# A fused graph network on one core: two of VectorE's subtractions change places with their neighbours

## The diff under test

Two operations of VectorE's round move ahead of a neighbour; no instruction is added, removed or altered. The low part of alpha (`aT_low`) now precedes the output sum of the pair three rounds older (`finish`). The low part of s3 (`s3_low`) now precedes the moments and the guarded variance of a coming pair's first norm.

```diff
                 if nxt is not None and nxt >= ON_TENSOR:
                     turn_rows(nxt, kn)
+                if a is not None:
+                    aT_low(a, k)
                 if d is not None:
                     finish(d, kd)
-                if a is not None:
-                    aT_low(a, k)
                 if i == 1:
                     shift(0, 3, 3)
...
                     y1_sum(a, k)
                 if b is not None:
                     m_low(b)
+                if c is not None and not tail(i):
+                    s3_low(c)
                 if (n := late_moments(i)) is not None:
                     moments(0, n, n % ROUND, lambda: None)
                     guard_variance(0, n, n % ROUND)
-                if c is not None and not tail(i):
-                    s3_low(c)
                 if a is not None:
                     y1_low(a, k)
                     p0_bias(a, k)
```

## What the kernel has to compute

```python
h = relu(layernorm(x))                                   # x: (128, 128, 256)
# attention layer: K = 3 hops
Xw = h @ Wv + bv
e = leaky_relu((Xw @ aw[:d])[:, None, :] + (Xw @ aw[d:])[:, :, None] + ab, 0.2)
alpha = adj * exp(e)                                     # adj: (128, 128, 128)
T = alpha / (sum(alpha, -1) + 1e-12)
H, Xk = 0, h
for k in range(3):
    H = H + Xk @ Wk[k] + bk[k]
    Xk = T @ Xk
x = x + relu(H)
# three graph convolutions
h = relu(layernorm(x))
y = relu(adj @ (h @ W1) + b1)
y = relu(adj @ (y @ W2) + b2)
x = x + adj @ (y @ W3) + b3
```

## Where the time went without the edit

| what | value |
|---|---|
| median of 3 runs | 877.57 us (876.8 to 878.27) |
| the profiled execution's own time | 879.86 us |
| its span | 878.1 us |
| TensorE, matmuls | 854.7 us busy, 97% of the span |
| VectorE (DVE) | 757.9 us, 86% |
| ScalarE (ACT) | 683.2 us, 78% |
| GpSimd (POOL) | 506.2 us, 58% |
| mean granted TensorE clock | 0.996 of full speed |

### One profiled run, no edit

The page is one execution under the profiler, slowest core; times in us unless marked ns, Lnnn a source line. Parts: engine busy times, 40 slices in busy tenths (PEclk is TensorE's granted clock), DMA queues, the critical chain, the costliest instruction groups (busy, mean ns, idle before and its releaser), DMA issues.

```text
span 878.1 us, 21032 instructions
## 1 busy us (share of the span) xinstructions
PE 854.7 (97%) x6236; PEld 792.8 (90%) x6236; DVE 757.9 (86%) x2001; ACT 683.2 (78%) x1671; POOL 506.2 (58%) x593
## 2 busy tenths in 40 slices
PE   6799999999999999999999999999999999999996
PEld 6799999999999999999999999999999999999995
DVE  4689899899899889898998998988998988998872
ACT  4587887887887887887787787787787787787773
POOL 3555655655655655655655655655665665665652
PEclk9899999999999999999999999999999999999999
DMA  8153343343343343343343343343343343344101
GB/s 204 32 114 75 90 109 73 91 109 77 88 109 77 93 104 80 89 105 82 92 100 83 95 96 84 93 96 84 95 96 87 92 94 88 92 94 97 44 25 37
DMA packets 245488, 78.19 MB, mean 89 GB/s; under 512 B 202368, under 2 KB 237312, under 8 KB 245376
## 3 DMA queue, kind: packets, MB, share of 16 engines
q1 hardware_dynamic: 244288, 75.81, 36.4%
q10 hardware_dynamic: 1088, 1.05, 0.4%
HBM read 44.04 MB, written 32.77 MB: 87 GB/s over the span
## 4 chain that ended last, share of the span: by engine, by line
DVE 27%; PE 26%; issue 25%; ACT 20%; DVEq 1%; DMA 0%; ACTq 0%; POOL 0%; POOLq 0%
PE bank L950 12%; ACT h L567 6%; PE bank_p L950 5%; PE bank_T L950 5%; ACT y_full L604 5%; DVE x L805 4%; DVE s_lo L659 4%; ACT m_hi L575 4%; DVE hb L794 4%; DVE stats L665 3%; DVE mv L675 3%; DVE adjT_full L722 3%; DVE alpha L738 3%; ACT y__hi L604 2%; ACT p L553 2%
## 5 line engine op out<-in xcount | busy, mean ns | idle before, releaser
L385 POOL TENSOR_TENSOR y__lo<-y_full,y__hi 128x256 fp32r<-128x256 f32 x256 | 183.7, 738 | 161.6 <-ACT y_full L604 161.6
L376 POOL TENSOR_TENSOR rstd<-veps,minus_half 128x2 f32<-128x2 f32 x128 | 89.7, 700 | 195.9 <-DVE veps L682 189.7
L950 PE MATMUL bank_p<-w_p_hi,h0T_hi 128*128 128x258 f32 (+1 forms) x512 | 176.8, 361 | 0.7 <-ACT h0T_hi L502 0.7
L950 PE MATMUL bank_p<-w_p_lo,h0T_hi 128*128 128x258 f32 (+1 forms) x512 | 166.6, 341 | 0.0
L950 PE MATMUL bank_p<-w_p_hi,h0T_lo 128*128 128x258 f32 (+1 forms) x512 | 141.3, 337 | 0.0
L950 PE MATMUL bank<-w_gcn_hi,y__hi 128*128 128x256 f32 x512 | 131.1, 291 | 1.6 <-ACT y__hi L604 1.3
L950 PE MATMUL bank<-w_gcn_lo,y__hi 128*128 128x256 f32 x512 | 125.2, 280 | 0.0
L604 ACT ACTIVATE y__hi<-bank,bias_col 128x256 fp32r<-128x256 f32 x256 | 119.7, 468 | 3.0 <-PE bank L950 3.0
L604 ACT ACTIVATE y_full<-bank,bias_col 128x256 f32<-128x256 f32 x256 | 120.5, 471 | 0.0
L480 ACT ACTIVATE h<-x_in,nshift,rstd 128x256 f32<-128x256 f32 x128 | 70.1, 595 | 52.7 <-DVE nshift L695 52.7
L950 PEld LDWEIGHTS bank_p<-w_p_hi,h0T_hi 128*128 128x128 f32 x512 | 96.9, 189 | 7.2 <-ACT h0T_hi L502 1.1
(11 more groups left out here) (95 smaller groups left out, 2358.0 us busy)
## 6 DMA issues: line engine op xcount, KB each, us to landing
x_in<-in_x SPq DMA_DIRECT2D x64, 256.0 KB, 3.4
x_new<-x_out SPq DMA_DIRECT2D x64, 256.0 KB, 2.6
h_rows<-h SPq DMA_DIRECT2D x61, 256.0 KB, 2.0
h_blocks<-h_rows SPq DMA_DIRECT2D x244, 64.0 KB, 2.5
adj_blocks<-in_adj SPq DMA_DIRECT2D x256, 32.0 KB, 2.0
w_raw<-in_L_gnn_Wk ACTq DMA_DIRECT2D x3, 256.0 KB, 7.2
w_raw<-in_L_gnn_W SPq DMA_DIRECT2D x3, 256.0 KB, 5.9
bk_bc<-in_L_gnn_bk SPq DMA_DIRECT2D x1, 384.0 KB, 6.0
```

What stands on the lines that cost most here:

```text
L376: pool.tensor_tensor(rstd[n][k % 2][:], veps[n][k % 2][:], minus_half[:], ALU.pow)\
L385: pool.tensor_tensor(y[n][1][:, c], y_full[n][:, c], plain(y[n][0][:, c]), ALU.subtract)\
L950: return pe.matmul(dst, stationary, moving, start=start, stop=stop, skip_group_check=True)
```

## Expected

The prediction took TensorE, 97% busy, as the limit, with two gaps of 0.47 us a round; 0.33 us times 61 rounds gives 20 us, 877.6 - 20 = 857.6, predicted as 857.5 us, range 848 to 868.

## Timing with the edit

Change in run time: -1.1%.

The changed kernel takes 867.91 us (median of 4 runs, 866.71 to 868.75), the kernel before 877.18 us; the ratio is 0.9892, with an interval from 0.9874 to 0.991. That is 9.3 us less, where 20 were forecast. The profiled execution took 867.2 us, its span is 865.4 us, and the granted clock is 0.996, as before.

A forecast was written before the change was run, and what follows sets the result against it.

The forecast's parts named there:

- a gap on TensorE: Before the weight load for the last aggregation, which waits for s_lo: 0.29 us a round without a load, said to close.
- a second gap of 0.18 us: In the last part of the attention product, TensorE waits 0.18 us for aT_lo behind the 0.65 us x_out; said to close.
- 0.47 us: Both TensorE gaps of a round summed, 0.29 + 0.18 us, which the forecast said can close.
- ScalarE's chain: The next limit on the round after m_hi's end and 20 matmuls, said to allow about 0.35 us of gain.
- 0.33 taken, 61 times: The gain taken per round, 0.33 us over 61 full rounds, 20 us in all.
- The other side: Veps meets GpSimd work before y1's low part, x_out delays the sums: 0.1 us a round added, 884 us; slower: chance 0.03.

## Afterwards

### Why the prediction was right in its direction and wrong in its size

The forecast was 20 us less, 857.5 us; measured were 9.3 us less, 867.91 us. The main cause of the gain is s3's low part alone, and the main cause of the shortfall is the residual sum x, which since the change runs into a GpSimd instruction and is held 0.2 us in each round.

- *s3's low part would come about 1 us earlier and close a gap on TensorE: right.* It starts 0.03 us after its high part, and the 0.29 us of idle time before its weight load are gone. With this move alone the kernel took 867.64 us against 878.06, all of the gain.
- *Alpha's low part would close a second gap of 0.18 us, and the two add up: wrong in the sum.* The gap did close, but with this move alone the kernel took 879.72 us against 878.06, a ratio of 1.0007 (0.999 to 1.0024). TensorE's order is one queue, but what set the round was a loop over four engines: the attention's output ay, the residual sum x, the second norm, the second convolution's output, its low part y_lo on GpSimd, and on to z3, the product that reads s3's low part s_lo, and ay. Before the change it went on from y_lo over GpSimd's next two instructions: the guarded variance veps ended within 0.03 us of the second of them, x1b, in each of 45 rounds, and s_lo, next in VectorE's order, started only with that end. A gap outside the loop is slack: closing it only lengthened the next waits on TensorE, those for y_lo and s_lo.
- *Of 0.47 us about 0.35 can go before ScalarE's chain sets the round; 0.33 taken, 61 times: the step that failed.* The room was there: from the second convolution's y_lo to the next x a round takes 6.94 us instead of 7.34, 0.40 us less. But the forecast named ScalarE's chain as the only other limit and put at nothing what an earlier ay would meet. TensorE's loads show no wait for ScalarE in the changed kernel between 200 and 800 us, only for y_lo (4.6 us, 26 times). And x went from 692 to 889 ns (medians): the first convolution's low part on GpSimd, also named y_lo, had been over 0.10 us before x began; now x begins 0.32 us before y_lo ends, and ends 0.56 us after it. With that the stretch from x to the second y_lo grew from 5.79 to 6.00 us. 0.40 less 0.21 is 0.19 us a round, over 61 rounds 11.6 us between the two profiled executions, whose spans differ by 12.7 us; the medians differ by 9.3 us, since the profiled execution of the kernel before, 879.86 us, lies above its median.
- *Shown by undoing the meeting:* with another GpSimd subtraction, adjT's low part, taken from ahead of the first y_lo and put where GpSimd was idle, y_lo ended 0.37 us before x, x took 0.69 us, and the kernel took 855.72 us, 22 us less than before and a round of 12.74 us. That this is so near the forecast 857.5 us does not bear the forecast out: it needed a change on GpSimd that the forecast did not have. With adjT's low part put directly behind the first y_lo, TensorE's new wait for that y_lo closed too, but x met adjT's low part instead, and the kernel stayed at 867.12 us.
- *The other side, named as moved waits that add 0.1 us a round:* the kind of thing was right, the place was not. veps does not hold y1's low part (0.28 us instead of 1.27), and x_out does not delay the sums, which still wait 0.36 us for TensorE at 500.96.

The meeting of x with GpSimd's work reads as follows in the rows: x has two inputs in SBUF, hb and x_in, and ended about 0.55 us after the GpSimd instruction that ran when it began, whichever that was. The Trainium skill ("SBUF — State Buffer", section "Who interferes with whom") states that a VectorE instruction with two SBUF inputs contends with a GpSimd instruction that reads SBUF, and that the later of the two is blocked until the first has ended. The traces agree: x waits for y_lo and for adjT_lo alike, and takes 0.69 us where neither runs.

### What to carry to other kernels

Before gaps on the busiest engine are summed, look which of them lie in the loop that sets the round; here one was worth all and the other nothing. Then look how much room the earlier work has against the other engines: the rows before showed y_lo ending only 0.10 us ahead of x (503.21 and 503.31), less than the 0.33 us that the forecast took. When a change pulls one engine's work forward against another's, list which instructions will newly run side by side: VectorE instructions with two inputs from SBUF and GpSimd's ones can hold each other. Here a spare place in GpSimd's queue was worth another 12 us (867.91 to 855.72 us) on top of the change of order on VectorE.

### What the runs showed of the hardware

An instruction that is held does not show as idle time but as a longer one: x at 889 instead of 692 ns, veps at 1.27 instead of 0.17 us, so the list of waits does not name them. veps reads one tile only and was held all the same, to within 0.03 us of the end of x1b; so two inputs are not the only case. It goes both ways. GpSimd's rstd, 0.69 us elsewhere, takes 1.07 us where VectorE's low part of y1, with two inputs from SBUF, was started first, as the kernel after shows on GpSimd's rows:

```profile
492.33 1.07 POOL L376 TENSOR_TENSOR rstd<-veps,minus_half 128x2 f32<-128x2 f32 x1
...
498.00 0.69 POOL L376 TENSOR_TENSOR rstd<-veps,minus_half 128x2 f32<-128x2 f32 x1 [2.50 <-DVE veps L682]
```

and on VectorE's:

```profile
492.17 0.68 DVE L659 TENSOR_TENSOR y_lo<-y_full,y_hi 128x512 fp32r<-128x512 f32 x1
```

A held x ended about 0.55 us after the GpSimd instruction that held it, against a length of 0.69 us alone; so, by an estimate from these two, about 0.14 us of its length passes while it is held. The held rstd, too, ended 0.55 us after y_lo (493.40 and 492.85).
